# A recurrent layer with gated experts: input side two tiles ahead, evacuations in halves, one bank for all small transposes

## The chip, the cores and the metric

The kernel runs on one core of one Trainium2 chip, as one program on that core alone. The metric is the time of an execution on the device in microseconds (us). Five engines work from queues of their own, each strictly in order, and wait for one another by semaphores: TensorE (PE, and its weight loads PEld), VectorE (DVE), ScalarE (ACT), GpSimd (POOL) and SyncE (SP, which issues most transfers).

## The reference, cut to what matters

Input x has 32 sequences of 256 tokens with 128 features. All is float32.

```python
xn = layernorm(x) * ln_w + ln_b
u  = xn @ Ws.T + bs + xn @ Wi.T + bi             # 16 states
h  = tanh(h @ A.T + u_t)                         # a scan over the 256 tokens of a sequence
x1 = layernorm(x + (H @ Wo.T + bo) * sigmoid(xn @ Wg.T + bg) + x)
scores = softmax(x1 @ gate_w.T)                  # 8 experts
idx = top_k(scores + gate_b, 2); weight = scores[idx]
expert(v) = silu((v @ w1 + b1) * (v @ w3 + b3)) @ w2 + b2        # 128 -> 176 -> 128
out = layernorm(x1 + sum of weight * expert_idx(x1) + shared_expert(x1))
```

## The kernel before, in words

**Tiles and slots.** The 256 tokens of a sequence are cut into 16 tiles of 16 steps; a tile holds 16 tokens of each of the 32 sequences, 512 rows. A tile's u for all 512 rows is one bank of PSUM (`pu`). A step of the recurrence is one small product on TensorE (`aT` with the 32 columns of the state before, L996) and one tanh on ScalarE (L534). The steps are numbered n = 0 to 255, and all other work is hung on these numbers, the slots: every engine walks through the same loop over n from BEGIN to END and issues what the tables put at that n. Slots below 0 and above 255 have no step. A slot has no duration of its own; it is over on an engine when that engine's instructions are through.

**What is hung on a tile.** The table `AT` gives, for tile k, the offset from slot 16 k of: the load of x, its moments on VectorE (`in_stats`), the reciprocal root on GpSimd (`in_rstd`, a power of -0.5), the normalization on ScalarE (`in_norm`), four transposes into the bank `pm` (`xnT`) and their evacuation by one activation over 512 columns, the gate product (`gate`, `gate_too`) and its tanh, the product for u (`u`, `u_too`); after the tile's 16 steps the output product (`ho`), its gating on VectorE (`og`), the transposes back (`ogT`), the residual (`x1`) with its moments, root and norm, the transposes `x1T` (in `pu`) with their evacuation, a second copy of x1 (`second`), and the router's `logits` in `pm`.

**Routing.** The table `ROUTE` does the same for each pair of tiles: softmax and top two on VectorE in parts (`top` to `take`), the rank of each row within its expert by products with a triangle of ones (`rank`, in `pm`), the row's place in an expert's region of a buffer in HBM (`place`), and its weight (`weigh`). Then GpSimd scatters the rows of x1 to `xs` by 16 indirect transfers a pair, one a slot (L453).

**Pages and units.** The 16 tiles form two halves of 8. When a half is routed, `table` computes which 256-row pages of `xs` belong to which expert, SP writes a page of zeros behind each of the 8 regions (`pads`, L345 to L350), and 39 pages are worked off. SP loads each page's rows (`xp`, L362) and its expert's weights (`wp`, L367) four slots ahead. A page goes through the stages T (transposes into the bank `pt`), xT (evacuation), w3a, w1a, wb (products up), t3a and t3b (bias on ScalarE), za and zb (gating on VectorE), silu, down and down_too, out (weighting on VectorE) and send (two indirect scatters to `ys` on GpSimd, L460). The shared expert is worked off in the same way, two halves a tile. Pages and shared halves are called units; each has a start slot (`lay_out_units`), and one of three tables of offsets (SPARSE, MIXED, DENSE) gives its stages, pushed later where a buffer of the unit before isn't free (`lay_out_stages`).

**Order and ends.** First-half pages start at slot 158 and run beside the recurrence to its end and some slots further; the second half's start at slot 286, one a slot. When all pages of a half are done, each of its tiles is summed (`SUM_AT`): SP loads a tile's two partial rows from `ys`, VectorE adds them and the shared part (`yb`) and takes moments, GpSimd the root, ScalarE normalizes, SP stores. First-half sums stand every fourth slot among the second half's pages; the last eight follow at the end. In slots without other TensorE work before the first page, `keep_busy` issues two products of constants whose result nobody reads.

In the code, `P`, `Q`, `E`, `TOK` and `PAGE` are 128, 4, 8, 512 and 256.

## Time and profile before

| | us |
|---|---|
| runs shown, median (lowest to highest) | 829.69 (828.91 to 832.62) |
| the profiled execution's own time | 827.45 |
| its span, first to last instruction | 825.7 |
| first and last tanh of the recurrence begin | 19.0 and 501.3 |
| mean granted TensorE clock, share of 2.4 GHz | 0.823 |

The profile is of one execution, taken by the hardware's profiler. A time is counted from the first instruction. In rows by line, "x16" is the count of instructions, then come the busy time in us and the mean length of one in ns, then the engine's idle time ahead of them and what ended it. Matmuls are pipelined and their ends are modelled. A granted clock of 1.00 is 2.4 GHz, 0.50 is 1.2 GHz.

### The profile page before, as it was taken

How to read it: one execution, taken by the hardware profiler on the slowest of the kernel's cores; microseconds unless marked ns; L12 is line 12 of the kernel's file. 1: busy time of each engine (PE TensorE's matmuls, PEld its weight loads, DVE VectorE, ACT ScalarE, POOL GpSimd, SP SyncE). 2: the span in 40 equal slices, each digit the busy share in tenths (PEclk: the TensorE clock that was granted, in tenths of full speed). 3: DMA queues.
4: the chain of work that ended last, by engine and by line, in shares of the span. 5: the costliest groups of instructions: out<-in, count | busy, mean ns of one | idle time of the engine just before them, and what ended most of it. 6: DMA issues, size and time to landing. Idle time of an engine off the chain costs nothing.

```text
span 825.7 us, 11143 instructions
## 1 busy us (share of the span) xinstructions
PE 556.4 (67%) x2919; PEld 449.7 (54%) x2919; DVE 341.3 (41%) x1395; ACT 342.9 (42%) x850; POOL 347.5 (42%) x418
## 2 busy tenths in 40 slices
PE   4998877977756776677777765677386766676600
PEld 2576665765635666666766664665265545564500
DVE  4336253463622353326232532454133334443364
ACT  2554353543412434343434333443154444454423
POOL 1112626245170225542553146546545444454632
PEclk9998897987956898997777879998698888878855
DMA  4700101011023404161221213331275556543152
GB/s 106 222 14 18 42 20 49 29 36 43 13 92 102 116 14 134 33 180 56 74 80 46 77 48 90 109 115 53 86 208 168 169 168 191 166 150 120 33 212 93
DMA packets 49188, 77.94 MB, mean 94 GB/s; under 512 B 11439, under 2 KB 27834, under 8 KB 49127
## 3 DMA queue, kind: packets, MB, share of 16 engines
q1 hardware_dynamic: 40028, 60.30, 24.9%
q0 software_dynamic: 9088, 16.94, 6.3%
q8 instruction: 24, 0.39, 0.2%
q14 instruction: 38, 0.30, 0.1%
q10 hardware_dynamic: 10, 0.00, 0.0%
HBM read 51.08 MB, written 27.96 MB: 96 GB/s over the span
## 4 chain that ended last, share of the span: by engine, by line
PE 40%; issue 16%; DVE 16%; ACT 11%; DMA 6%; SPq 6%; another core or an unknown queue 3%; POOL 2%; DVEq 1%; ACTq 0%; POOLq 0%
PE py L975 6%; PE py L976 5%; PE pu L996 5%; PE p L963 5%; PE p L958 4%; PE ph L968 4%; ACT hid L526 3%; DMA weights<-ys 3%; DVE z L803 2%; PE pu L918 2%; DMA ys<-yp,xp 2%; ACT xn L501 2%; ACT t3b L519 2%; ACT yn L501 2%
## 5 line engine op out<-in xcount | busy, mean ns | idle before, releaser
L460 POOL DMA_INDIRECT ys<-yp,xp x156 | 154.2, 988 | 200.0 <-DVE yp L819 152.1
L534 ACT ACTIVATE hT<-pu,bu 16x32 f32<-16x32 f32 x256 | 78.5, 307 | 246.2 <-PE pu L996 193.8
L453 POOL DMA_INDIRECT xs<-x,place_i x128 | 125.6, 981 | 49.9 <-issue 34.8
L996 PEld LDWEIGHTS pu<-hT,aT 128*128 128x128 f32 x512 | 98.1, 216 | 80.4 <-ACT hT L534 56.6
L975 PE MATMUL py<-wp,hid 128*128 128x128 f32 x312 | 74.5, 326 | 67.3 <-ACT hid L526 38.3
L526 ACT ACTIVATE hid<-z 128x512 f32<-128x512 f32 x110 | 69.2, 629 | 119.0 <-DVE z L803 104.0
L996 PE MATMUL pu<-hT,aT 128*128 128x32 f32 x512 | 99.5, 283 | 28.1 <-ACT hT L534 17.6
L975 PEld LDWEIGHTS py<-wp,hid 128*128 128x128 f32 x312 | 57.0, 222 | 85.2 <-issue 64.6
L798 DVE SCALAR_TENSOR_TENSOR z<-p,wp,t3a 128x256 f32<-128x256 f32 x78 | 37.5, 480 | 142.3 <-ACT t3a L514 93.3
L963 PE MATMUL p<-xpT,wp 128*128 128x256 f32 x156 | 58.7, 464 | 49.4 <-DVE z L798 46.8
L976 PE MATMUL py<-wp,hid 128*128 128x128 f32 x312 | 70.3, 313 | 0.0
L963 PEld LDWEIGHTS p<-xpT,wp 128*128 128x128 f32 x156 | 33.1, 227 | 60.8 <-DVE z L798 51.8
L968 PE MATMUL ph<-xpT,wp 128*128 128x256 f32 x156 | 55.5, 442 | 13.8 <-DVE z L803 10.0
L958 PE MATMUL p<-xpT,wp 128*128 128x256 f32 x156 | 54.8, 437 | 7.6 <-ACT t3a L514 4.8
L976 PEld LDWEIGHTS py<-wp,hid 128*128 128x128 f32 x312 | 56.7, 227 | 0.0
L819 DVE TENSOR_TENSOR yp<-py,xp 128x256 f32<-128x256 f32 x78 | 32.3, 415 | 49.9 <-PE py L976 28.7
L564 ACT ACTIVATE xpT<-pt 128x256 f32<-128x256 f32 x78 | 29.3, 376 | 45.4 <-remote 22.6
L975 PE MATMUL py<-weights,hid 128*128 128x128 f32 x128 | 36.2, 373 | 17.7 <-ACT hid L526 15.2
L803 DVE SCALAR_TENSOR_TENSOR z<-ph,wp,t3b 48x256 f32<-48x256 f32 x78 | 37.0, 474 | 23.7 <-ACT t3b L519 13.0
L439 POOL TENSOR_TENSOR ve_in<-mv_in,eps 128x4 f32<-128x4 f32 x16 | 3.4, 210 | 101.3 <-DVE mv_in L642 101.1
L798 DVE SCALAR_TENSOR_TENSOR z<-p,weights,t3a 128x256 f32<-128x256 f32 x32 | 15.2, 475 | 70.2 <-ACT t3a L514 44.5
L968 PEld LDWEIGHTS ph<-xpT,wp 128*128 128x128 f32 x156 | 32.2, 224 | 21.4 <-DVE z L803 11.2
(187 smaller groups left out, 1053.0 us busy)
## 6 DMA issues: line engine op xcount, KB each, us to landing
wp<-packed SPq DMA_DIRECT2D x78, 320.0 KB
xp<-xs SPq DMA_DIRECT2D x78, 130.0 KB
weights<-ys SPq DMA_DIRECT2D x16, 512.0 KB, 4.3
xt<-in_L_attn_x SPq DMA_DIRECT2D x16, 256.0 KB, 3.1
out<-yn SPq DMA_DIRECT2D x16, 256.0 KB, 2.4
packed<-weights SPq DMA_DIRECT2D x1, 2560.0 KB, 10.1
ys<-yp,xp POOLq DMA_INDIRECT x156
xs<-pad SPq DMA_DIRECT2D x18, 130.0 KB
```

The source lines that it names most:

```text
L453: g.indirect_dma_start(out=xs[chunk_of(k)][:, :], out_offset=bass.IndirectOffsetOnAxis(ap=place_i[b % (NE // 2)][:, c, t * Q + q:t * Q + q ...
L460: g.indirect_dma_start(out=ys[:, :], out_offset=bass.IndirectOffsetOnAxis(ap=xp[j % NX][:, h, DEST:DEST + 1].bitcast(int32), axis=0), in_= ...
L526: nc.scalar.activation(hid[u % NH][:, :], z[u % 2][:, :], ACT.Silu).then_inc(hid_ready, 1)
L534: nc.scalar.activation(hT[k % 2][0:N, c], pu[k % 2][0:N, c], ACT.Tanh, bias=bu[:, 0:1]).then_inc(h_ready, 1)
L798: nc.vector.scalar_tensor_tensor(out=z[u % 2][:, 0:PAGE], in0=p1[:, 0:PAGE], scalar=packed_of(u)[:, BIAS:BIAS + 1], in1=t3a[u % 2][:, :], ...
L803: nc.vector.scalar_tensor_tensor(out=z[u % 2][0:REST, PAGE:2 * PAGE], in0=ph[0:REST, 0:PAGE], scalar=packed_of(u)[0:REST, BIAS + 2:BIAS + ...
L958: nc.tensor.matmul(p3[:, 0:PAGE], w[:, W3A:W3A + P], src, start=True, stop=True).then_inc(w3_ps, 1)
L963: nc.tensor.matmul(p1[:, 0:PAGE], w[:, W1A:W1A + P], src, start=True, stop=True).then_inc(w1_ps, 1)
L968: nc.tensor.matmul(ph[:, 0:PAGE], w[:, WB:WB + P], src, start=True, stop=True).then_inc(wb_ps, 1)
L975: nc.tensor.matmul(o, hid[u % NH][:, h * P:(h + 1) * P], w[:, W2A:W2A + D], start=True, stop=False)
L976: ins = nc.tensor.matmul(o, hid[u % NH][:, PAGE + h * P:PAGE + (h + 1) * P], w[:, W2B:W2B + D], start=False, stop=True)
L996: nc.tensor.matmul(pu[k % 2][:, step_cols(t)], aT[:, :], before, start=False, stop=True, skip_group_check=True).then_inc(h_ps, 1)
```

## The change

- Tables of offsets: the parts of a tile's input side stand 1 (u) to 24 (moments) slots earlier than before, and begin more than two tiles ahead of its steps; the routing parts stand two or three slots apart where they stood one apart; the stages of SPARSE and MIXED are spread over 14 and 11 slots, where the last was 9 and 7; DENSE is shortened to 4.
- First pages start at slot 202 (158 before), second-half pages at 314 (286). The shared halves of the last four tiles are held back until after the last step and interleaved there with 10 late pages (15 before).
- Activations over 512 columns (`xnT_out`, `gate_out`, `x1T_out`) and the four of `in_norm` and of the output's normalization go in parts over successive slots.
- `x1T` (before in `pu`), ranks and counts (before in `pm`) use the bank `pt` of the pages' transposes; `transposer_free` waits until it is read, and the layout (`HELD`) moves a page's transposes past these.
- Units' instructions of one slot are issued unit by unit, not stage by stage; in VectorE's queue `out` stands ahead of the gating.
- More buffers for xnT, gth, x1T, xt, xpT, yo and yn (which take x's buffers at the end); 8 tiles of x1 rows, not 10; waits for scatters by pair, not by half.
- The second copy of x1 becomes a transfer from SP. A sum's parts stand in four slots, its load two slots ahead (one before), its store is issued by ScalarE. The last sums stand two slots apart, not one.
- `keep_busy` is gone.

```diff
-    AT = dict(load=-40, in_stats=-14, in_rstd=-13, in_scale=-12, in_norm=-11, in_norm_too=-10, xnT=-8, xnT_out=-7, gate=-6, gate_too=-5,
-              gate_out=-4, u=-4, u_too=-3, ho=16, ho_too=17, og=18, ogT=20, x1=21, mid_rstd=22, mid_norm=24, x1T=25, x1T_out=26,
-              second=27, logits=29, logits_out=30, shared=26)
-    ROUTE = dict(top=31, tanh=32, exp=33, score=34, best=35, take=36, rank=37, place=38, weigh=39, count=39, table=40, scatter=40)
-    PAD_AT, PAGE_AT = 41, 46
+    AT = dict(load=-48, in_stats=-38, in_rstd=-36, in_scale=-30, in_norm=-27, xnT=-19, xnT_out=-17, gate=-14, gate_out=-11, u=-5,
+              ho=16, og=19, ogT=21, x1=23, mid_stats=24, mid_rstd=25, mid_norm=29, second=31, x1T=32, x1T_out=34,
+              logits=40, logits_out=42, shared=37)
+    ROUTE = dict(top=44, tanh=46, exp=48, score=50, best=52, take=54, rank=57, place=59, weigh=60, count=60, table=61, scatter=62)
+    PAD_AT, PAGE_AT = 63, (90, 74)
...
-    SPARSE = dict(zip(STAGES, (0, 0, 1, 2, 3, 2, 3, 4, 4, 5, 6, 7, 8, 9)))
-    MIXED = dict(zip(STAGES, (0, 1, 2, 2, 3, 3, 3, 4, 4, 4, 5, 5, 6, 7)))
-    DENSE = dict(zip(STAGES, (0, 1, 2, 2, 2, 3, 3, 3, 3, 3, 4, 4, 4, 5)))
+    SPARSE = dict(zip(STAGES, (0, 0, 1, 2, 3, 3, 4, 5, 6, 8, 10, 11, 13, 14)))
+    MIXED = dict(zip(STAGES, (0, 1, 3, 3, 4, 4, 5, 5, 6, 7, 9, 9, 10, 11)))
+    DENSE = dict(zip(STAGES, (0, 0, 1, 1, 1, 1, 1, 1, 1, 1, 3, 3, 3, 4)))
...
+    HELD = [(STEPS * k + AT["x1T"], STEPS * k + AT["x1T_out"] + 1) for k in range(TILES)]
+    HELD += [(STEPS * k + ROUTE["rank"], STEPS * k + ROUTE["place"]) for k in range(1, TILES, 2)]
+    HELD += [(STEPS * k + ROUTE["count"], STEPS * k + ROUTE["table"]) for k in LAST]
...
+                while any(a < slot["T"] + step and slot["T"] < b or a == slot["T"] for a, b in HELD):
+                    slot["T"] += 1
...
-                k = summed(n, -1)
+                k = summed(n, -2)
...
-                k = summed(n, 3)
-                if k is not None:
-                    sp.wait_ge(normed["out"], TURN[k] + 1)
-                    sp.dma_start(ov[k], yn[TURN[k] % 2][:, :, :].rearrange("p q d -> p (q d)")).then_inc(out_stored[TURN[k] % 2], 16)
+                k = event("second", n)
+                if k is not None:
+                    sp.wait_ge(normed["mid"], k + 1)
+                    sp.dma_start(x1_rows(k, 1), x1_rows(k, 0)).then_inc(second_copied, 16)
...
-                    nc.scalar.activation(xnT[:, :], pm[:, :], ACT.Identity, scale=lnw, bias=lnb).then_inc(xnT_ready, 1)
+                for h in range(2):
+                    cols = slice(h * PAGE, (h + 1) * PAGE)
+                    k = event("xnT_out", n, h)
+                    if k is not None:
+                        act.wait_ge(xnT_ps, k + 1)
+                        ins = nc.scalar.activation(xnT[k % 2][:, cols], pm[:, cols], ACT.Identity, scale=lnw, bias=lnb)
...
+            def transposer_free(n):
+                wait(pe, x1T_ready, sum(STEPS * k + AT["x1T"] < n for k in range(TILES)))
+                wait(pe, place_ready, sum(STEPS * (2 * b + 1) + ROUTE["rank"] < n for b in range(TILES // 2)))
+                counts = sum(STEPS * k + ROUTE["count"] < n for k in LAST)
+                wait(pe, table_step, TABLE * (counts - 1) + 1)
+                wait(pe, xpT_ready, sum(slot["T"] < n for slot, unit in zip(SLOT, UNITS) if unit[1] == "page"))
...
-                    keep_busy()
```

## Rows read from the trace of the kernel before

**Rows 1.** Busy time by stage: stretch and length in us, engines' busy us, PEclk, DMA, GB/s

```profile
0.00:19.00 19.00, 6.82 (x22) 4.65 (x23) 8.25 (x38) 4.64 (x9) 3.74 (x24) 1.00 0.35 91
19.00:257.30 238.30, 186.85 (x1004) 139.30 (x1002) 104.25 (x518) 102.09 (x286) 87.85 (x111) 0.84 0.18 56
257.30:501.60 244.30, 177.77 (x940) 156.12 (x941) 97.27 (x405) 101.60 (x265) 98.73 (x113) 0.83 0.28 81
501.60:563.20 61.60, 41.53 (x252) 34.85 (x253) 29.46 (x111) 27.10 (x57) 30.14 (x33) 0.94 0.33 96
563.20:598.60 35.40, 16.48 (x70) 13.27 (x69) 8.80 (x29) 7.23 (x15) 23.28 (x24) 0.71 0.25 77
598.60:783.30 184.70, 126.97 (x638) 101.50 (x636) 72.31 (x209) 87.13 (x191) 90.16 (x98) 0.83 0.51 153
783.30:825.70 42.40, 0.00 (x0) 0.00 (x0) 20.92 (x88) 13.06 (x32) 13.57 (x17) 0.50 0.42 148
```

**Rows 2.** The same for tile 2 and for the routing tile behind it

```profile
48.60:67.00 18.40, 16.58 (x102) 12.72 (x102) 7.67 (x30) 10.44 (x30) 2.54 (x5) 1.00 0.06 15
67.00:95.70 28.70, 21.30 (x117) 16.39 (x117) 15.70 (x90) 10.82 (x31) 14.92 (x19) 0.84 0.12 36
```

**Rows 3.** Timeline, a routing tile: start us, length, engine, line, instruction [idle before]

```profile
118.19 0.42 PE L996 MATMUL pu<-hT,aT 128*128 128x32 f32 x2
...
118.43 0.68 PE L958 MATMUL p<-x1T,weights 128*128 128x256 f32 x2
...
118.64 0.31 ACT L534 ACTIVATE hT<-pu,bu 16x32 f32<-16x32 f32 x1 [0.51 <-PE pu L996]
...
119.46 0.31 ACT L534 ACTIVATE hT<-pu,bu 16x32 f32<-16x32 f32 x1 [0.51 <-PE pu L996]
...
123.00 0.20 PE L930 MATMUL pm<-sel,tri 128*128 128x64 bf16 x1 [2.54 <-DVE held L714]
```

**Rows 4.** Stages of rows 1 with the silu of each unit (L526) alone: ACT busy (x)

```profile
257.30:501.60 244.30, 22.04 (x36) 0.83 0.28 81
501.60:563.20 61.60, 8.81 (x14) 0.94 0.33 96
```

**Rows 5.** Timeline, recurrence with pages, ScalarE

```profile
303.42 0.63 ACT L526 ACTIVATE hid<-z 128x512 f32<-128x512 f32 x1 [2.01 <-DVE z L803]
```

**Rows 6.** Timeline, between the halves' pages, GpSimd and SP

```profile
592.32 0.96 POOL L453 DMA_INDIRECT xs<-x,place_i  x1 [0.30 <-issue]
...
569.08 22.73 SPq L349 DMA_DIRECT2D xs<-pad  x8
595.57 0.35 SPq L362 DMA_DIRECT2D xp<-xs  x1
```

**Rows 7.** Timeline, the second half's pages

```profile
629.50 1.65 ACT L501 ACTIVATE yn<-yo,shift_out,rstd_out 128x128 f32<-128x128 f32 x4
...
639.73 0.31 SPq L397 DMA_DIRECT2D weights<-ys  x1
...
640.09 0.63 SPq L402 DMA_DIRECT2D out<-yn  x1
...
643.92 0.69 DVE L888 TENSOR_TENSOR ysum<-weights 128x512 f32<-128x512 f32 x1 [4.41 <-DMA weights<-ys]
...
647.08 1.22 PE L963 MATMUL p<-xpT,wp 128*128 128x256 f32 x2 [5.50 <-DVE z L798]
...
656.30 0.46 PE L975 MATMUL py<-wp,hid 128*128 128x128 f32 x2
...
658.91 0.46 PE L975 MATMUL py<-wp,hid 128*128 128x128 f32 x2
```

**Rows 8.** Groups of instructions by line: busy us, mean ns of one, idle before

```profile
L453 POOL DMA_INDIRECT xs<-x,place_i x128 | 125.6, 981 | 49.9 <-issue 34.8 <-DVE x L750 15.1
L982 PE MATMUL pt<-idle,ones 128*128 128x512 bf16 x112 | 37.8, 422 | 0.0
L442 POOL TENSOR_TENSOR rstd_in<-ve_in,neghalf 128x4 f32<-128x4 f32 x16 | 16.5, 1034 | 1.2
```

More of the change, by code:

```diff
@@ L75, in lay_out_units @@
         start = {}
-        for k in range(TILES):
+        for k in range(TILES - HELD_BACK):
             for g in range(2):
@@ L80, in lay_out_units @@
         for c in range(len(CHUNKS)):
[L81 removed]
+            lo = STEPS * LAST[c] + PAGE_AT[c]
             if c + 1 < len(CHUNKS):
[L83 to L95 removed]
+                hi = STEPS * LAST[c + 1] + PAGE_AT[c + 1]
+                chain = [n for n in range(lo, STEPS * TILES) if n not in start]
+                after = [n for n in range(max(lo, STEPS * TILES), hi) if n not in start]
+                early = PAGES[c] - LATE
+                for i in range(early):
+                    start[chain[i * len(chain) // early]] = ("page", j, c)
+                    j += 1
+                shared = [("shared", k, g) for k in range(TILES - HELD_BACK, TILES) for g in range(2)]
+                units = len(shared) + LATE
+                for i in range(units):
+                    if i * LATE // units < (i + 1) * LATE // units:
+                        what = ("page", j, c)
+                        j += 1
+                    else:
+                        what = shared.pop(0)
+                    start[after[i * len(after) // units]] = what
+            else:
+                for n in range(lo, lo + PAGES[c]):
+                    start[n] = ("page", j, c)
+                    j += 1
         return [(n, *start[n]) for n in sorted(start)]
@@ L127, in lay_out_stages @@
             slots.append(slot)
+            if kind == "page":
+                pages.append(slot)
         return slots
@@ L133, in stage, with units_at @@
         return [u for u, slot in enumerate(SLOT) if slot[what] == n]
+    def units_at(n, *whats):
+        return [u for u, slot in enumerate(SLOT) if any(slot[what] == n for what in whats)]
     def pages_at(what, n):
@@ L208, in rnn_gate_moe_block @@
         xn = sb("xn", [P, Q, D])
-        xnT = sb("xnT", [D, TOK])
-        gth = [sb(f"gth{i}", [D, TOK]) for i in range(2)]
+        xnT = [sb(f"xnT{i}", [D, TOK]) for i in range(2)]
+        gth = [sb(f"gth{i}", [D, TOK]) for i in range(NG)]
         hT = [sb(f"hT{i}", [P, TOK]) for i in range(2)]
@@ L214, in rnn_gate_moe_block @@
         x1 = sb("x1", [P, NE * 2 * Q, ROW])
-        x1T = [sb(f"x1T{i}", [D, TOK]) for i in range(3)]
+        x1T = [sb(f"x1T{i}", [D, TOK]) for i in range(NS)]
         yb = [sb(f"yb{k}", [P, Q, D]) for k in range(TILES)]
@@ L534, in _ @@
                     nc.scalar.activation(hT[k % 2][0:N, c], pu[k % 2][0:N, c], ACT.Tanh, bias=bu[:, 0:1]).then_inc(h_ready, 1)
[L535 to L536 removed]
+                for q in range(Q):
+                    k = event("in_norm", n, q)
                     if k is not None:
                         wait(act, xnT_ps, k)
[L539 removed]
@@ L978, in down, with first_after @@
                     ins.then_inc(down_ps, 1)
-            def keep_busy():
-                for _ in range(2):
-                    nc.tensor.matmul(pt[:, :], ones[:, :], idle[:, :], start=True, stop=True)
-            first_page = UNITS[UNIT_OF_PAGE[0]][0]
-            worked = {n for n in range(first_page) if any(stage(what, n) for what in ("w3a", "w1a", "wb", "down", "down_too"))
-                      or any(event(what, n) is not None for what in ("xnT", "gate", "gate_too", "u", "u_too", "ho", "ho_too", "ogT", "x1T", "logits"))}
+            def first_after(what, then, k):
+                return sum(STEPS * i + AT[what] < STEPS * k + AT[then] for i in range(TILES))
+            def transposer_free(n):
[4 more added lines that the diff above has]
+                wait(pe, xpT_ready, sum(slot["T"] < n for slot, unit in zip(SLOT, UNITS) if unit[1] == "page"))
             for n in range(BEGIN, END):
```

283 lines of the change are left out of this document (143 added, 140 removed).

## The prediction

> **What bounds the kernel now.** I read the busy time by stage first [rows 1]. The cuts are: first recurrence step (19.0), first pages (257.3), last step (501.6), last routing weights (563.2), first page of the second half (598.6), last scatter (783.3). No engine is full: over the seven stages TensorE is busy some 555 us of 825.7, every other under 350. So the time is not an amount of work; it is queues that stand in order behind one another's results. Each stage shows its own form.
>
> *Recurrence without pages (238 us).* Tile 2, which has every kind of work but no routing, took 18.40 us at full clock; the next, with routing, 28.70 us [rows 2]. The bare slot is short: from one tanh to the next 0.82 us, with one product beside it [rows 3]. What makes a routing tile long is seen in the same group: the rank products stand on TensorE one slot after the selection that feeds them, TensorE waited 2.54 us, and the recurrence stood behind.
>
> *Recurrence with pages (244 us).* 36 units (pages and shared halves) in 244.3 us, 6.8 us each [rows 4]. A page costs TensorE only 2.61 us where nothing waits (two starts of the down product, 656.30 and 658.91 [rows 7]). The loss is lockstep: ScalarE stood 2.01 us for the second half of z of its own slot [rows 5], with the next tanh behind.
>
> *After the last step (324 us).* 61.6 us with 14 units, 4.4 us each [rows 1, 4]; 35.4 us in which the pads and the last scatters run and TensorE works 16.5 us; 184.7 us for the second half's 39 pages, 4.7 us a page; 42.4 us of sums. In the 184.7 us VectorE waits for the partial sums of the first half: a load went out at 639.73, VectorE had it at 643.92 after a wait of 4.41 us, and TensorE stood 5.50 us behind [rows 7]. There are eight such sums, each beside four pages that alone would take 10.4 us.
>
> **The change, stage by stage.** An item is 0.43 us of TensorE at 2.4 GHz: a page is six (three up, two down halves, one pair of transposes), 2.61 / 6. A shared unit is five.
>
> *Setup.* xnT, gate and u keep their order ahead of step 0, but tile 1's norm and transposes now stand there too: a root (1.03 us [rows 8], some 1.3 with its addition), four activations (1.65 us [rows 7]) and one item, most of it in present waits. 19 becomes 20 us (19 to 22.4).
>
> *Slots 0 to 201, no pages (12.6 tiles).* Pages started at slot 158 and now start at 202. A tile holds 21 items (xnT, ogT, x1T one each; gate, u, ho, logits two each; ten shared), 9.0 us, and 16 steps of 0.42 us on TensorE [rows 3]: 15.7 us if it never waited. Producers now stand two or more slots ahead of consumers: take 54, rank 57, place 59; rstd 25, norm 29. So waits like the 2.54 us go. The 512-wide activations no longer hold up a tanh; their halves are three more instructions a tile, each with a fixed part under the 0.31 us of a whole tanh [rows 3], so under 1 us, in ScalarE's gaps. Two slots of a tile are crowded (ho, x1T, wb, down in slot 0; logits, wb, down in slot 8), about 2 us each. Bounds: 15.7 us a tile from below; from above the present mean of a plain and a routing tile, (18.4 + 28.7) / 2 = 23.6. I take 18.5, the row of tile 2, since routing then falls into gaps as the other work does there: 12.6 x 18.5 = 234 us (198 to 297). The second copy of x1 leaves VectorE for a transfer from SP; there it waits for the norm of slot 29 while SP stands at 31, and the page loads behind it are needed no sooner than slot 36: nothing.
>
> The 112 constant products cost 37.8 us of TensorE [rows 8], nearly all beside a tanh: taking them out gives nothing directly. They also kept TensorE busy; that is a rival below.
>
> *Slots 202 to 255, with pages.* By the layout 28 pages and 3 shared units come through here. TensorE: 28 x 2.61 + 3 x 2.2 + 54 x 0.42 + 3.4 tiles x 9 items x 0.43 = 115 us. GpSimd: a scatter is 0.98 us and about 0.28 us of issue [rows 8]; 52 of pages and 32 of x1, 84 x 1.26, and four roots: 111 us. Both are nearly full. Bounds: 115 from below; from above the present 6.8 us a unit, 31 x 6.8 = 211 us. The same TensorE sum for the present stage gives about 155 of 244 us, a factor of 1.57. Now w3a, t3a, za, silu and down stand a slot or more apart, but not everywhere: where a page's transposes give way to x1T or the ranks in the shared bank, its stages fall into one slot again (six of 29 pages). I take 1.28, midway between 1 and 1.57: 147 us.
>
> *Routing of the last tile.* 45 slots with 14 units and two unfinished ones. GpSimd: 20 scatters of pages and 16 of x1, 36 x 1.26 = 45 us; TensorE 16 x 2.5 + 4 = 44. I take 52 us (45 to 61.6). Then the eight pads, 22.73 us on SP, and the last 16 scatters, done at 592.32; the first load left at 595.57 [rows 6]. That path stays. Two pages of the first half are now loaded only behind the pads, some 6 us more of work, while fewer late pages stand between the last scatters: 38 us for 35.4. Together 90 us (80 to 97).
>
> *The second half's pages.* The load of a sum stands two slots ahead, no longer one. SP can't run far ahead: the weights of a page four slots on wait for the down product of the page seven before it, which in the new layout ends in SP's own slot; before, one slot later. So the load leaves about two slots, 5.5 us, ahead of its use, against 4.2 us from issue to VectorE [rows 7]; before, it left in the slot of its use. Most of the eight waits go. Late next is ScalarE: 2.6 us a page in step with the others, and per sum 1.65 us of normalization and 0.63 us for the store that moves there (its price on SP [rows 7]), over four pages: 3.2 us a page. GpSimd has 2 x 1.26 a page and a root a sum, 2.9 us. 32 x 3.2 + 7 x 2.6 = 121 us, and some 9 us for sums whose scale waits for a root behind GpSimd's scatters: 130 us (102, which is 39 x 2.61, to 184.7).
>
> *Sums at the end.* Load, VectorE, GpSimd, VectorE in a chain as now; yo has three buffers, but the scale still waits for the root: 42 us.
>
> Sum: 20 + 234 + 147 + 90 + 130 + 42 = 663 us against the span of 825.7. The profiled run itself took 827.45, 1.75 more than its span, and the median shown, 829.69, is 2.2 above that: 667 us.
>
> **A rule against it.** The granted clock is 1.00 in tile 2, 0.84 in the routing tile [rows 2], 0.94 with 14 units and 0.71 in the 35.4 us where TensorE mostly waits [rows 1]: it goes with gaps. By the rows, 21 items and 16 steps leave TensorE busy 15.7 of 18.5 us, so the first stretch stays up without the constant products: 234 us. The Trainium skill ("TensorE: Matmul & The Clock Gate", section "Loop structure matters more than you think") says that waits between products, not their number, let the clock fall, and the constant products fill such waits. By that rule, taken alone, the stretch could run at 1.2 GHz, and twice 15.7 us a tile make 396 us.
>
> **The rivals.**
> 1. *The page stage is no denser.* GpSimd's scatters of x1 come one a slot between those of pages, yp's five buffers fill, VectorE waits, and all with it. For: GpSimd and TensorE are both nearly full. Against: the present 2.01 us waits are of another kind. At 6.8 us a unit: 667 + 64 = 731 us.
> 2. *The sums wait as before*, so that the earlier load doesn't do what it says: SP's page loads hold it. For: they hold it now. Against: the wait they stand in ends a slot sooner. 184.7 for 130: 722 us.
> 3. *Better.* The slots run close to TensorE's sum, 16.5 us a tile (208) and 122 us with pages: 616 us.
> 4. *Slower than before: the clock.* Without the constant products TensorE works at 1.2 GHz throughout and bounds each stage with twice its sum: 396 + 230 + 88 + 38 + 204, and 62 for both ends, 1018, as a run 1022 us. It decides from the point where 163 of these 355 us are lost, 46% of the way. Against: TensorE is denser in every stage than now, where the long stages have 0.83.
>
> **How the numbers follow.** Forecast 0.60, rivals 0.15, 0.07, 0.11 and 0.05; 0.02 for no change. The likeliest time is 667 us, its own range 630 to 705. To leave out no more than 2 in 10 the range reaches to rivals 1 and 2 above, and towards 3 below: 612 to 740 us. A change under 0.5%, 4 us, can't be told from none here. Faster 0.93, same 0.02, slower 0.05.
>
> **What would show it.** Right: the last tanh near 400 us; routing tiles within 2 us of the others; rank products without a wait; 28 pages between slots 202 and 255 in about 150 us; VectorE's waits for the partial sums under 10 us in the second half's pages; the first load of that half some 32 us after the last routing weights; clock above 0.85 until the last step. Wrong: tiles of 24 us in the first stretch; ScalarE's tanh behind a page's evacuation as now; yp's scatters named in VectorE's waits; VectorE over 4 us at each sum; or long stretches at 0.50.

## The result, and the profile after

The changed kernel took 761.28 us, median of 10 runs (758.0 to 775.3), the kernel before 828.48 us (821.6 to 837.51) beside it: a ratio of 0.92, 95% interval 0.9155 to 0.9244. It is faster, by 67 us and not by the 163 forecast: 667 was predicted, with a range of 612 to 740, and the time lies outside that range. The profiled execution took 765.33 us, its span is 763.5.

The view by stage answers to [rows 1]; the cuts are the landmarks of the prediction's sum (first step, step 202, last step, last routing weights, first page of the second half, last scatter). Columns as there.

```profile
0.00:17.90 17.90, 7.85 (x25) 5.22 (x25) 10.45 (x55) 7.12 (x16) 6.12 (x28) 1.00 0.26 62
17.90:284.80 266.90, 215.25 (x1115) 175.49 (x1115) 123.71 (x627) 131.48 (x393) 94.56 (x123) 0.77 0.25 73
284.80:437.10 152.30, 117.57 (x667) 101.28 (x668) 59.25 (x209) 70.45 (x191) 82.66 (x90) 0.85 0.40 115
437.10:508.60 71.50, 51.46 (x296) 42.03 (x296) 37.19 (x168) 28.48 (x61) 40.69 (x43) 0.83 0.28 81
508.60:549.00 40.40, 15.79 (x65) 13.35 (x64) 9.35 (x31) 7.11 (x15) 18.93 (x21) 0.62 0.33 103
549.00:718.20 169.20, 122.90 (x643) 97.37 (x641) 71.45 (x209) 87.50 (x192) 94.33 (x99) 0.88 0.53 162
718.20:763.50 45.30, 0.00 (x0) 0.00 (x0) 20.95 (x88) 13.29 (x32) 12.92 (x16) 0.50 0.39 145
```

Against the terms of the sum, with the kernel before cut at the same landmarks:

| stage | forecast | before | after | after less forecast |
|---|---|---|---|---|
| setup | 20 | 19.0 | 17.9 | -2.1 |
| slots 0 to 201 | 234 | 345.3 | 266.9 | +32.9 |
| slots 202 to 255 | 147 | 137.1 | 152.3 | +5.3 |
| last step to last routing weights | 52 | 61.8 | 71.5 | +19.5 |
| to the first page of the second half | 38 | 35.2 | 40.4 | +2.4 |
| second half's pages | 130 | 185.4 | 169.2 | +39.2 |
| sums | 42 | 41.9 | 45.3 | +3.3 |

Three terms make 92 of the 100 us that were missed. Tiles 4 to 8 show the first of them, and answer to [rows 2]:

```profile
86.89:104.83 17.94, 16.33 (x103) 13.45 (x103) 12.70 (x76) 10.94 (x32) 4.89 (x8) 0.90 0.07 19
104.83:133.75 28.92, 22.39 (x94) 18.57 (x94) 9.32 (x37) 11.13 (x33) 16.15 (x19) 0.65 0.21 63
133.75:151.70 17.95, 16.37 (x104) 13.47 (x104) 12.69 (x76) 10.80 (x32) 5.13 (x8) 0.90 0.08 20
151.70:176.10 24.40, 17.75 (x94) 14.62 (x94) 9.22 (x37) 11.13 (x33) 15.87 (x19) 0.79 0.22 71
176.10:192.91 16.81, 15.23 (x104) 11.96 (x104) 12.79 (x77) 10.81 (x32) 4.29 (x7) 1.00 0.03 9
```

Plain tiles take 17 to 18 us, a little under the 18.5 forecast. The routing's VectorE work now falls into these even tiles (76 instructions), and costs them nothing. The odd tiles 5 and 7 stay long, though they have fewer instructions on TensorE and VectorE and as many on ScalarE. Only GpSimd has more, 16 us: it scatters x1 there. It isn't the wait that the prediction blamed either. The rank products waited 10.1 us in all before and don't wait any more (first fence before, second after):

```profile
L930 PE MATMUL pm<-sel,tri 128*128 128x64 bf16 x8 | 1.7, 211 | 10.1 <-DVE held L714 7.6 <-DVE held L712 2.5
```

```profile
L979 PE MATMUL pt<-sel,tri 128*128 128x64 bf16 x8 | 1.6, 200 | 0.0
```

The timeline of tile 5 shows what that looks like (bracket: idle before, and what ended it).

```profile
108.30 0.42 PE L1048 MATMUL pu<-hT,aT 128*128 128x32 f32 x2 [0.21 <-issue]
...
108.56 0.96 POOL L486 DMA_INDIRECT xs<-x,place_i  x1 [0.30 <-issue]
...
109.82 0.96 POOL L486 DMA_INDIRECT xs<-x,place_i  x1 [0.31 <-issue]
110.76 0.31 ACT L567 ACTIVATE hT<-pu,bu 16x32 f32<-16x32 f32 x1 [1.80 <-remote]
...
114.69 0.63 PE L1048 MATMUL pu<-hT,aT 128*128 128x32 f32 x2 [0.67 <-issue]
114.87 0.95 POOL L486 DMA_INDIRECT xs<-x,place_i  x1 [0.30 <-issue]
...
117.90 0.31 ACT L567 ACTIVATE hT<-pu,bu 16x32 f32<-16x32 f32 x1 [2.04 <-remote]
```

A step's product starts at 108.30 and by its length is over at 108.72. ScalarE has been free from 108.96, and its tanh starts at 110.76; a few steps on, 117.90 follows a product of 114.69. In [rows 3] 0.45 us lay between a product's start and its tanh. Meanwhile GpSimd issues one scatter every 1.26 us without a pause. "Remote" says that the view found no instruction on the core whose end explains the wait: that is the row to stop at. The longest group of these in the whole profile is the tanh's (us in total, times, longest):

```profile
ACT hT L567 <- remote: 48.8, 15, 7.3
```

All 64 of them, 200 us together, stand on ScalarE and VectorE, before instructions that read a product of TensorE. The kernel before had 27 of the same kind, 95 us.

The same is seen on SP. Its rows answer to [rows 6]:

```profile
514.62 23.03 SPq L381 DMA_DIRECT2D xs<-pad  x8
538.40 0.35 SPq L395 DMA_DIRECT2D xp<-xs  x1
...
542.95 0.33 SPq L395 DMA_DIRECT2D xp<-xs  x1
```

and GpSimd's last scatter of x1 starts at 531.05. In the second half's pages VectorE's sum of the partial rows, which stood 37.4 us for its loads before, doesn't wait any more; GpSimd's waits come to the front:

```profile
L932 DVE TENSOR_TENSOR ysum<-weights 128x512 f32<-128x512 f32 x8 | 5.4, 674 | 0.0
```

```profile
POOL ve_out L472 <- DVE mv_out L690: 29.7, 6, 6.5
POOL ys L493 <- DVE yp L863: 20.5, 6, 9.0
```

(The second fence: waiting instruction, what it waited for, us in total, times, longest.)

### The profile page after: what moved, and what is told of

Read it like the earlier page. It is cut to its first block, busy times and chain, and to the rows that moved or that the text cites. A ratio compares the mean times of both kernels' runs of the same rounds, so it can differ in the third digit from the quotient of the medians.

```text
span 763.5 us, 11224 instructions
## 1 busy us (share of the span) xinstructions
PE 530.8 (70%) x2807; PEld 434.7 (57%) x2807; DVE 332.4 (44%) x1378; ACT 345.4 (45%) x898; POOL 350.2 (46%) x418
## 4 chain that ended last, share of the span: by engine, by line
PE 44%; issue 21%; ACT 12%; another core or an unknown queue 9%; DVE 6%; SPq 3%; POOL 3%; DVEq 1%; DMA 1%; ACTq 1%; POOLq 0%
PE pu L1048 9%; PE py L1024 5%; PE p L1012 5%; PE p L1007 4%; PE py L1025 4%; PE ph L1017 4%; ACT hT L567 3%; ACT hid L558 2%; PE pt L1117 2%; PE pm L967 2%; ACT xn L533 2%; PE pu L1075 2%; ACT t3b L551 2%; PE pm L1100 1%
## 5 line engine op out<-in xcount | busy, mean ns | idle before, releaser
L1048 PEld LDWEIGHTS pu<-hT,aT 128*128 128x128 f32 x512 | 105.5, 233 | 96.5 <-ACT hT L567 62.8
L1048 PE MATMUL pu<-hT,aT 128*128 128x32 f32 x512 | 107.9, 300 | 53.7 <-ACT hT L567 36.5
L1024 PE MATMUL py<-wp,hid 128*128 128x128 f32 x312 | 72.6, 318 | 25.1 <-DVE yp L863 20.5
L1024 PEld LDWEIGHTS py<-wp,hid 128*128 128x128 f32 x312 | 55.9, 216 | 37.7 <-DVE yp L863 27.6
L1025 PE MATMUL py<-wp,hid 128*128 128x128 f32 x312 | 67.1, 301 | 0.0
L1007 PE MATMUL p<-xpT,wp 128*128 128x256 f32 x156 | 54.7, 436 | 10.2 <-ACT xpT L605 4.8
L472 POOL TENSOR_TENSOR ve_mid<-mv_mid,eps 128x4 f32<-128x4 f32 x16 | 3.2, 202 | 127.1 <-DVE mv_mid L690 127.1
L1117 PE MATMUL pt<-ident,xp 128*128 128x128 f32 x156 | 34.1, 304 | 39.3 <-DMA xp<-xs 21.3
L551 ACT ACTIVATE t3b<-ph,wp 48x256 f32<-48x256 f32 x78 | 36.7, 470 | 54.6 <-remote 33.1
L1012 PE MATMUL p<-xpT,wp 128*128 128x256 f32 x156 | 54.8, 437 | 8.6 <-DVE z L842 7.4
L847 DVE SCALAR_TENSOR_TENSOR z<-ph,wp,t3b 48x256 f32<-48x256 f32 x78 | 37.0, 474 | 45.5 <-ACT t3b L551 23.3
L1025 PEld LDWEIGHTS py<-wp,hid 128*128 128x128 f32 x312 | 54.1, 217 | 0.0
L546 ACT ACTIVATE t3a<-p,wp 128x256 f32<-128x256 f32 x78 | 36.4, 467 | 30.9 <-PE p L1007 14.1
L1117 PEld LDWEIGHTS pt<-ident,xp 128*128 128x128 f32 x156 | 20.9, 158 | 46.2 <-issue 23.9
```

What stands on the lines that cost most here:

```text
L551: nc.scalar.activation(t3b[u % 2][:, :], ph[REST3:REST3 + REST, 0:PAGE], ACT.Identity, bias=bias_of(u, 3, REST, REST3)).then_inc(t3b_ready, 1)
L1007: nc.tensor.matmul(p3[:, 0:PAGE], w[:, W3A:W3A + P], src, start=True, stop=True).then_inc(w3_ps, 1)
L1012: nc.tensor.matmul(p1[:, 0:PAGE], w[:, W1A:W1A + P], src, start=True, stop=True).then_inc(w1_ps, 1)
L1024: nc.tensor.matmul(o, hid[u % NH][:, h * P:(h + 1) * P], w[:, W2A:W2A + D], start=True, stop=False)
L1025: ins = nc.tensor.matmul(o, hid[u % NH][:, PAGE + h * P:PAGE + (h + 1) * P], w[:, W2B:W2B + D], start=False, stop=True)
L1048: nc.tensor.matmul(pu[k % 2][:, step_cols(t)], aT[:, :], before, start=False, stop=True, skip_group_check=True).then_inc(h_ps, 1)
```

## The experiments

Each is an edit of the changed kernel unless it says otherwise. Ratios are to the kernel before in the same job; the changed kernel, run again without an edit, had 0.9288 (0.9201 to 0.9376) beside e5, e6 and e7.

**e1_spread.** Theory 1 from here on: indirect scatters that GpSimd issues without a pause hold up the other engines.

```diff
-                found += [(b, i) for i in range(4 * Q) if n == first + i // rate]
+                found += [(b, i) for i in range(4 * Q) if n == (first + i // rate if closes(b) else first + 2 * i)]
```

> One edit: the 16 scatters of x1 of a pair of tiles stand one every two slots, no longer one a slot; only the two pairs that close a half keep two a slot. Theory 1: while GpSimd issues indirect scatters without a pause, results of the other engines reach their waiters late from about the fifth scatter of such a run on; with a pause after each it doesn't come to that. Then the long routing tiles 5, 7 and 9 (28.9, 24.4 and 26.8 us beside 17.9) fall to under 20 us, slots 202 to 255 lose some 15 of 152 us, and the median falls from 761 to 720 to 735 us. Rival 1: each scatter has its own price for the others, wherever it stands: the even tiles grow by what the odd ones lose, and the median stays within 5 us. Rival 2: it is VectorE's routing chain that makes these tiles long, not the scatters: tiles 5, 7 and 9 stay over 24 us.

Ratio 0.896 (0.8884 to 0.9037), against 0.92: some 2.5% less, 20 us where theory 1 gave 26 to 41. The timeline shows why the edit was weak. GpSimd isn't held by slots; it runs ahead until a root or a weight stops it. The scatters came in groups of six and seven, 1.27 us apart, behind each root. Inconclusive between theory 1 and rival 1.

**e2_ladder.** Scatters added where there were none.

```diff
+        LADDER = {4: (4, 1), 6: (8, 1), 8: (12, 1), 10: (12, 0)}
...
+                many, lands = LADDER.get(tile, (0, 0))
+                if 1 <= at <= many:
...
+                    rows = lane if lands else beyond
+                    g.indirect_dma_start(out=spare[turn[0] if lands else 0][:, :],
+                                         out_offset=bass.IndirectOffsetOnAxis(ap=rows[:, 0:1], axis=0),
+                                         in_=pad[:, 0, 0:D], in_offset=None, bounds_check=P - 1, oob_is_err=False)
...
```

> Work is added: dummy indirect scatters of a 128-row tile of zeros to rows of HBM that nobody reads, one a slot, in plain tiles without any scatter of their own: 4 in tile 4, 8 in tile 6, 12 in tile 8, and 12 in tile 10 whose indices lie past the bound, so that nothing is moved. These tiles take 17.9, 18.0, 16.8 and 18.0 us now. Theory 1 (a run without pause holds up the others from about its fifth scatter): tile 4 under 19, tile 6 at 20 to 23, tile 8 at 23 to 28 us. Rival 1 (a price for each scatter): the excess is in proportion, about 0.6 us a scatter: 20.3, 22.8 and 24 us. Rival 2 (scatters aren't the cause): all stay within 1 us. If it is the data that lands, tile 10 stays at 18; if it is GpSimd's making of the transfer, tile 10 is as long as tile 8.

One run, 805.45 us. Tiles 4, 6, 8 and 10 by windows:

```profile
90.53:107.48 16.95, 15.34 (x103) 12.07 (x104) 12.68 (x76) 10.95 (x32) 4.13 (x7) 1.00 0.02 6
136.18:160.42 24.24, 16.68 (x92) 13.84 (x93) 12.96 (x76) 10.91 (x32) 8.41 (x12) 0.72 0.05 17
188.84:215.87 27.03, 18.99 (x94) 16.25 (x93) 13.02 (x76) 10.91 (x32) 13.55 (x17) 0.68 0.13 37
244.95:273.51 28.56, 18.37 (x93) 15.86 (x93) 16.54 (x92) 10.91 (x32) 15.26 (x19) 0.67 0.04 8
```

Four scatters cost nothing (GpSimd, ahead of its slots, issued them at the end of tile 3; tiles 3 and 4 together took 36.3 us, 35.8 in the profile of the unedited kernel). The longer groups ran ten in a row, joined to the last ones of x1, and cost 6 and 10 us. Twelve whose indices lie past the bound cost as much as twelve that land, so it isn't the bytes: in the run of ten GpSimd's queue moved 0.14 MB there and 0.66 MB with those that land, in 320 packets each. Whether it is GpSimd's making of the transfer or its packets isn't parted by this run. Rival 1 and rival 2 fall; 0.6 us for each scatter would have shown at four.

**e8_kinds.** What on GpSimd does it: ten memsets, ten plain transfers, seven indirect scatters that wait for every second step, and ten indirect scatters in a row.

```diff
+                if n == 14:
...
+                    for i in range(10):
+                        g.memset(filler[:, :], 0.0).then_inc(lanes_made, 1)
...
+                if n == 30:
+                    g.wait_ge(h_ready, n)
+                    for i in range(10):
+                        g.dma_start(spare[i][:, :], pad[:, 0, 0:D]).then_inc(spare_done, 16)
+                if 46 <= n < 60 and n % 2 == 0 or n == 62:
+                    g.wait_ge(h_ready, n)
+                    for i in range(10 if n == 62 else 1):
...
```

> Work of four kinds is added to GpSimd's queue ahead of the first scatter of x1, where tiles take 17 to 19.4 us: ten memsets of 512 columns in a row (falls into tile 1), ten plain transfers of 128 rows to HBM in a row, issued by GpSimd (tile 2), seven indirect scatters that wait for every second step (tile 3), ten indirect scatters in a row (tile 4). Theory 1 (a run of indirect scatters without pause holds up the others): tile 4 grows by 3 to 8 us with all three compute engines idle at once some 7 to 10 us into the run; tile 3 by less than 1.5. If any busy GpSimd does it, tile 1 grows as well; if any transfer that GpSimd makes does it, tile 2 does; if only indirect ones, neither. Rival (a price for each scatter): tile 3 grows by 4 us and tile 4 by 6.

One run. Tiles 0 to 4 by windows:

```profile
18.13:35.79 17.66, 13.33 (x45) 11.20 (x46) 2.56 (x13) 7.90 (x25) 4.29 (x7) 1.00 0.83 200
35.79:53.64 17.85, 14.67 (x53) 12.42 (x54) 5.05 (x23) 7.96 (x24) 7.23 (x14) 1.00 0.46 154
53.64:68.18 14.54, 13.35 (x80) 9.89 (x80) 5.85 (x25) 9.48 (x29) 7.75 (x15) 1.00 0.21 62
68.18:89.18 21.00, 19.16 (x93) 15.98 (x93) 9.33 (x37) 10.95 (x34) 11.42 (x13) 0.76 0.19 61
89.18:116.66 27.48, 21.00 (x102) 17.82 (x103) 12.99 (x76) 11.07 (x32) 13.66 (x18) 0.69 0.16 47
```

Memsets and plain transfers leave their tiles as they were, but a group of these lasted only 5.8 and 5.6 us, so of longer ones this says nothing. (The clock of 1.00 in the first two rows is no reading: the clock's records begin at 52.0 us in this profile, and two products of 256 columns follow each other 0.57 us apart in these tiles, 0.30 in the third.) Seven scatters apart cost 1.6 to 3.1 us: 21.0, where the unedited kernel's two profiles have 19.4 and 17.9, and the first three of the ten fall into this tile too. Ten in a row cost 10 us (27.5 against 17 to 18), two more than the most expected. Same instructions, some 0.2 to 0.4 us each with a pause and 1.0 without: theory 1 holds.

**e5_paced.** The scatters of x1 really spread, by a wait on the recurrence.

```diff
                 for b, i in scatters(n):
+                    if n < STEPS * TILES:
+                        g.wait_ge(h_ready, n)
                     scatter_in(b, i)
```

and in `scatters` one every second slot; two in three slots for the pair that closes the first half.

> The run e1_spread didn't spread: GpSimd's queue is held by the roots and not by the slots, and the scatters still came in groups of six and seven without pause. Here each scatter of x1 waits for a step of the recurrence: one every two steps, one every one and a half for the pair that closes the first half; after the last step they are as before, unpaced. Theory 1 (a run of more than about five scatters without pause holds up all others): no such run before slot 202, tiles 5 to 10 sum to under 118 us (132.9 now; six plain tiles would be 107), tile 11 falls from 35.4 to under 25, the stretch to slot 202 from 267 to under 245 us, and the median is 20 to 35 us under that of the unedited kernel in the same job. Rival 1 (a price for each scatter): tiles 5 to 10 stay within 4 us of 132.9. Rival 2: scatters that end later hold the buffers of x1 and the first pages, and what tiles 5 to 11 gain is given back behind slot 202.

Ratio 0.8684 (0.8614 to 0.8755), 723.04 us against 771.59 unedited: 48 us, more than expected. The stretch to slot 202, and tiles 5 to 7:

```profile
17.16:248.95 231.79, 204.32 (x1115) 166.15 (x1115) 123.67 (x627) 130.97 (x393) 95.32 (x123) 0.84 0.26 76
103.73:125.82 22.09, 20.26 (x94) 17.15 (x94) 9.32 (x37) 11.04 (x34) 11.21 (x15) 0.69 0.25 75
125.82:143.75 17.93, 16.34 (x104) 13.43 (x104) 12.70 (x76) 10.80 (x32) 10.56 (x14) 0.90 0.15 45
143.75:160.56 16.81, 14.99 (x94) 11.69 (x94) 9.21 (x37) 10.92 (x33) 10.23 (x14) 1.00 0.19 60
```

Tiles 5 to 10 sum to 112.5 us (136.6 unedited), tile 11 took 20.6 (35.8). Up to the last step nothing was given back: slots 202 to 255 took 140.4 (155.1). Rivals 1 and 2 fall.

**e13_before.** The same wait in the kernel before, but for the pairs that close a half.

> The kernel before the change with one edit of its own: its scatters of x1, but for the two pairs that close a half, wait for the recurrence's steps, one every two, as in e5_paced. If the long routing tiles of the kernel before (28.5 and 28.6 us for tiles 5 and 7) were made by its ranks' waits, as the prediction read them, they stay over 25 us and the median within 5 us of before. If they were made by the run of scatters as well, they fall to 20 to 23 us, tile 9 from 43.6 to under 35, and the median by 10 to 25 us; then part of the gain forecast for spreading the routing was never there to be had by it.

Ratio 0.9768 (0.968 to 0.9855), 18 us. Tiles 5 and 7 took 23.3 and 23.5 us, where they had 28.5 and 28.6; tile 9, with a closing pair that the edit leaves as it is, stayed at 43.4, where under 35 was expected. So of the 9 us by which a routing tile stood above a plain one (19.5) in the kernel before, five were the run of scatters; the other four are what is left, the routing and the spaced scatters together.

**e4_constant.** The constant products back, in the 42 slots before slot 202 that have no other product.

```diff
+                if 0 <= n < first_page and n not in worked:
...
+                    transposer_free(n)
+                    keep_busy()
```

> One part undone: products of constants whose result nobody reads, two in each of the 42 slots before slot 202 that have no other work for TensorE (the kernel before had 56 such slots). Theory of the clock: without them the granted clock fell to 0.77 in slots 0 to 201 (0.85 there before), and this is part of the 33 us by which that stretch is longer than forecast: with them the clock is over 0.85 and the stretch falls from 267 to under 255 us, the median to under 752. Rival: the clock falls because TensorE is held up in the odd tiles, and the products are issued in slots that have little to fill: clock within 0.03 and median within 4 us.

Ratio 0.906 (0.9002 to 0.9117), against 0.92 in another job. The stretch to slot 202 fell to 254.3 us at 0.85, as the theory of the clock had it: 12.6 us less than in the first profile of the changed kernel, 17.3 less than in the second. The first four tiles of the changed kernel, then of this one:

```profile
17.90:86.90 69.00, 58.17 (x268) 47.19 (x269) 23.12 (x101) 36.13 (x111) 9.64 (x17) 0.73 0.38 105
```

```profile
17.73:75.81 58.08, 56.74 (x314) 35.90 (x317) 22.86 (x101) 35.94 (x111) 9.68 (x17) 1.00 0.45 123
```

11 us of it are there, where the least other work stands, with 46 more recorded products.

**e7_pads.** SP writes the pads only when the half's scatters have landed.

```diff
                 sp.wait_ge(table_ready, c + 1)
+                for b in range(FIRST[c] // 2, LAST[c] // 2 + 1):
+                    sp.wait_ge(xs_scattered[b], PAIR_DONE)
```

> One wait is added: SP writes the eight pads of a half only when the last scatters of x1 of that half have landed. The pads of the second half took 23.0 us on SP beside these scatters. Theory: a pad costs SP 1.1 us by itself (the last two, behind the last scatter, took that), and the rest is SP's own instructions held up during the scatters' run: the eight then take 9 us, and the first load of the second half goes out within 3 us of where it did, some 34 us behind the last routing weights. Rival: 23 us is the price of eight pads: the first load goes out 12 to 20 us later, and the whole is that much longer.

```profile
555.56 8.19 SPq L383 DMA_DIRECT2D xs<-pad  x8
564.51 0.35 SPq L397 DMA_DIRECT2D xp<-xs  x1
...
569.04 0.33 SPq L397 DMA_DIRECT2D xp<-xs  x1
```

Eight pads take 8.19 us, not 23.03: SP's own instructions are held up by the scatters as well. The first load of the second half left 40.2 us behind the last routing weights (34.3 after the change, 35.4 in its second run), five or six later and not three; far from the rival's 12 to 20. The whole took 790.81 us in its one run, 19 above the unedited kernel; 12 of these stand ahead of the last step, where the same wait holds the first half's pads.

**e9_half, e10_sums, e6_root: the second half's pages.** One scatter a page left out, so that half of those partial rows stay zero (one run); the first half's sums moved to the end (one run); the root of a sum one slot later on GpSimd:

```diff
...
+                    if j >= BASE_PAGE[1]:
+                        break
```

```diff
+    for i in range(CHUNKS[0]):
+        SUM_AT[FIRST[0] + i] = max(SUM_AT[k] for k in range(FIRST[1], TILES)) + 2 * (i + 1) if i == 0 else SUM_AT[FIRST[0] + i - 1] + 2
...
```

```diff
-                k = summed(n, 2)
+                k = summed(n, 3)
                 if k is not None:
                     rsqrt("out", TURN[k], eps1)
...
```

> Work is left out: of the two scatters of each page of the second half the second isn't made, so half of those partial rows stay zero (they are zeroed early by 32 plain transfers from SP, in slots 20 to 51, which lengthens the first tiles somewhat). Theory: the second half's pages, 170 us where 130 were forecast, are long because two scatters a page keep GpSimd issuing nearly without pause: with one, the stretch from the first transposes of that half to the last scatter falls to 120 to 140 us. Rival: VectorE's and ScalarE's work and the sums set it: it stays over 155 us.

> One part is moved: the first half's eight sums no longer stand among the second half's pages but behind the last sums, two slots apart. The 39 pages then run with no sum beside them. The forecast had 2.61 us for a page without a sum and 3.2 with one. If the pages alone go at TensorE's pace: 102 to 110 us for the stretch (some 168 now), and then the sums were mis-sized at 60 us instead of 28. If the scatters hold the pages up: 125 to 145 us, and sums and scatters share the miss. If sums cost nothing there: over 155 us. The end grows by eight sums at about 5 us, 40 us.

> One edit in the sums: their root on GpSimd, the scale, the normalization and the store stand one slot later, so that GpSimd has the scatters of one more page ahead of the root and waits less for VectorE's moments with scatters queued behind it. Theory: in the second half's pages GpSimd waited 29.7 us for moments in six waits, and behind each wait the scatters of four pages came as a run of eight without pause, which held up the other engines by 1 to 4 us: waits under 15 us, runs of eight gone, the stretch of these pages down from 170 to 150 to 160 us, median 10 to 20 us under the unedited kernel. Rival: these pages are bound by VectorE's and ScalarE's work for the sums: the stretch stays within 5 us and the waits only change place.

The stretch in each of the three, in this order:

```profile
562.10:693.10 131.00, 109.56 (x643) 88.06 (x641) 70.61 (x209) 86.26 (x191) 53.63 (x60) 0.96 0.63 193
```

```profile
547.80:698.60 150.80, 116.39 (x643) 95.82 (x641) 52.64 (x121) 75.22 (x160) 81.60 (x83) 0.91 0.50 142
```

```profile
564.90:719.60 154.70, 118.45 (x643) 96.00 (x641) 71.13 (x208) 86.00 (x188) 91.92 (x97) 0.90 0.58 177
```

With one scatter a page the 39 pages and eight sums take 131.0 us: the second scatter of each page alone is worth 38 us, where 39 were missed. Without sums they take 150.8, between the two last bounds given: the sums are 18, where the forecast had 28 for them. The two can't be added, as each was taken out with the other in place. The root one slot later takes GpSimd's 29.7 us of waiting for moments to 0.2, and the runs of eight scatters behind each such wait become mostly runs of two to six; the stretch falls by 13 us against the second run of the unedited kernel (167.6). Over the whole, 0.919 (0.9116 to 0.9264) beside 0.9288 can't be told apart.

**e12_half, e14_late, e3_second: the last tile's routing.** Half the first-half pages' scatters left out (as in e9_half, with `j < BASE_PAGE[1]`; one run); the 18 late units started at slot 286; the second copy of x1 on VectorE again:

```diff
-                after = [n for n in range(max(lo, STEPS * TILES), hi) if n not in start]
+                after = [n for n in range(STEPS * TILES + 30, hi) if n not in start]
```

```diff
-                    sp.dma_start(x1_rows(k, 1), x1_rows(k, 0)).then_inc(second_copied, 16)
...
+                    nc.vector.tensor_copy(x1_rows(k, 1), x1_rows(k, 0)).then_inc(second_copied, 16)
```

> Work is left out: of the two scatters of each page of the first half the second isn't made, so half of those partial rows stay zero (they are zeroed early by 32 plain transfers from SP). The changed kernel otherwise. Question: what makes the stretch from the last tanh to the last routing weights 71.5 us where 52 were forecast. Theory: the scatters, 20 of pages beside 16 of x1 without a pause: with ten fewer the stretch falls to under 60 us, and slots 202 to 255 from 152 to under 135. Rival: the chain of the last tile stands behind the units' own work on the other engines, 16 of them in 45 slots: the stretch stays over 66 us while slots 202 to 255 shorten.

> One line of the layout: the ten late pages and eight held-back shared halves start at slots 286 to 313, behind most of the last tile's chain, and no longer at 256 to 313 beside it; the changed kernel otherwise. Theory: the last tile's own chain (output product, norm, routing) needs far less than 71.5 us, and what stretches it are the units that stand between its parts in the queues: the stretch from the last tanh to the last routing weights falls under 55 us. What the units then cost falls beside the pads and the last scatters, where TensorE worked 21 of 46 us; the gap to the first page of the second half grows from 40 to 50 or 60 us, and the median stays within 10 us. Rival: the chain's own waits set it: it stays over 64 us.

> One part undone: the second copy of x1 is made by VectorE again, in its slot, and not by a transfer that SP issues. Theory: after the last step SP stood from 439.1 to 458.4 us at the copy of tile 15, behind the norm of that tile, with page loads queued behind it; without it these loads go out up to 19 us sooner, TensorE's wait of 21 us for the last first-half page stays (it stands behind the pads), and the stretch from the last tanh to the last routing weights (71.5 us) falls to about 62: the median falls by 6 to 12 us from 761. Rival: the loads of that time are not what the end of the routing waits for (pages have three or more in hand), and VectorE's copies, some 1 us each in 16 tiles, cost as much as they save: within 4 us.

From last step to last weights: 67.1 us in e12_half (slots 202 to 255: 134.0), 55.8 in e14_late, 68.5 in e3_second. Without an edit there it took 68.9 to 76.4 us in the other runs, so the first and the last are hardly told from nothing. The 16 us of e14_late are the units that stand between the parts of the chain; in the kernel of e11_all the same line is worth 11 (e15_all_late, 64.5 against 75.6). The scatters of x1 are left out in none of these: 17 in a row, 13 of them of x1, start at 459.46 us in the changed kernel, and VectorE stands 15.2 us there for a product. But in e5_paced no run of scatters in this stretch, save one at its very end, is longer than six, and it took 72.2 us, so these runs alone don't make it long. What e14_late gains there it pays back: the gap grew to 49.4 us and the second half's pages to 182.6 (48.5 and 170.3 in e15_all_late, 30.7 and 154.8 without the line), ratio 0.9244 (0.9194 to 0.9295). e3_second as a whole is the same as the changed kernel, 0.917 (0.9097 to 0.9243); its rival was right.

**e11_all, e15_all_late.** e5_paced, e6_root and e4_constant together; then with e14_late's line as well.

> Three edits together on the changed kernel: the scatters of x1 wait for the recurrence's steps (as in e5_paced), the root of a sum stands one slot later (e6_root), and products of constants fill the free slots before slot 202 (e4_constant). If the gains are of separate places they add up: 0.868 of the kernel before by the first, about 0.015 less by the constants and 0.008 less by the root, 0.84 to 0.85. Rival: with the scatters paced the clock is up anyway, and the constants add nothing or stand in the way: 0.86 to 0.875.

> The same line in the kernel of e11_all. There the stretch was 75.6 us and the gap to the first page of the second half 30.7. Theory: under 55 and 40 to 50, the ratio to the kernel before 0.82 to 0.84 (0.837 without). Rival: the units come too late for the second half's first pages and the whole is slower, 0.84 to 0.86.

e11_all: 691.96 us, ratio 0.8368 (0.8317 to 0.8419): the fastest here, and a little better than the parts added up. Its profile has 42 waits put down to "remote", 94 us in all, where the changed kernel had 64 and 200. e15_all_late: 0.8473 (0.8423 to 0.8524), on its rival's side. The stages of e11_all up to the second half's pages:

```profile
17.50:231.30 213.80, 199.18 (x1199) 144.33 (x1197) 123.65 (x627) 130.69 (x394) 95.37 (x123) 0.98 0.28 82
231.30:368.10 136.80, 113.19 (x669) 99.82 (x670) 59.51 (x210) 70.27 (x190) 75.34 (x82) 0.90 0.48 140
368.10:443.80 75.70, 54.00 (x293) 45.33 (x291) 37.36 (x166) 28.39 (x61) 47.69 (x52) 0.84 0.28 82
443.80:474.40 30.60, 14.67 (x68) 11.66 (x66) 9.38 (x30) 7.11 (x15) 19.66 (x21) 0.67 0.38 112
474.40:629.20 154.80, 118.83 (x643) 95.45 (x642) 70.88 (x208) 85.89 (x188) 91.72 (x97) 0.91 0.60 183
```

Tiles 5 to 10 take 16.8 to 16.9 us each, routing or not.

## Why the prediction was wrong, step by step

*Setup, 20.* 17.9 us: two under, and one under its lower bound.

*Slots 0 to 201, 234.* Wrong by 33 us, and by two errors. The first: the row of tile 2 (18.40 us, [rows 2]) was right for tiles without scatters (17 to 18 us), but the prediction blamed the 28.70 of the tile behind it on the ranks' wait of 2.54 us ([rows 3]), and gave GpSimd's 14.92 us in that very row no part in it. The waits of the ranks went, as planned, and the odd tiles stayed long; e13_before shows five of those nine us to be the scatters. These stayed, and pacing them takes 40 us off the stretch (271.6 to 231.8 in one job). That 231.8 is so near to 234 is luck: the second error is in it, and with both mended (e11_all) the stretch took 213.8, since most of its tiles take 13 to 17 us, under the 18.5 taken. The step "the first stretch stays up without the constant products" failed: 0.77 was granted, not over 0.85, and 0.73 in the first four tiles, which were never costed apart. The rule of the Trainium skill that the prediction weighed ("TensorE: Matmul & The Clock Gate", section "Loop structure matters more than you think") points the right way there: tiles 0 to 3 fell from 69.0 to 58.1 us when their gaps were filled. Rival 4 read it for the whole kernel and gave 1022; its share here is 13 to 18 us (e4_constant against the two profiles of the changed kernel; 18 from e5_paced to e11_all).

*Slots 202 to 255, 147.* 152.3: right as a size, and in part by luck. The factor of 1.28 stood for crowded slots; with the scatters of x1 paced the stage took 140.4, with half the pages' scatters 134.0, so 12 to 18 us of it are a cost that the prediction didn't have.

*Routing of the last tile, 52.* Wrong: 71.5, outside its bounds of 45 to 61.6. The sum added GpSimd's and TensorE's work as if each engine had only to be busy enough; but the units stand in the queues between the parts of a chain that waits part by part. With the units moved behind most of it, it took 55.8 (e14_late), and 64.5 in the kernel of e11_all. What the rest above 52 is stays open.

*The gap, 38.* 40.4, and the first load 34.3 us behind the weights, 32 forecast. But "eight pads, 22.73 us on SP" ([rows 6]) is no price of pads: they take 8.19.

*The second half's pages, 130.* Wrong by 39. The step on the sums' loads was right: VectorE's 37.4 us of waits are gone. "GpSimd has 2 x 1.26 a page, 2.9 us", under ScalarE's 3.2 and so hidden, is the step that failed: those scatters do fit into their own queue, but one of the two a page costs 38 us in the others'. The rate of 3.2 us a page isn't refuted: with half of the scatters the stretch took 131.0, though the sums measured 18 us and not the 28 in it.

*Sums, 42.* 45.3: right within three. *The second copy, "nothing"*: right on the whole; SP did stand from 439.05 to 458.39 behind the last norm, a wait that was not foreseen, with page loads behind it.

Of the rivals, 1 came nearest in size (731) but for another stage; 2 and 3 didn't happen; 4 did in small. Rival 1 named GpSimd's scatters, but by way of full buffers; none had a price that GpSimd's instructions put on other engines. Of the signs of being wrong, "tiles of 24 us in the first stretch" came, and the last tanh was at 437.1, not near 400. Of the signs of being right there came the rank products without a wait, no waits for the partial sums, and the first load 34.3 us behind the weights.

## What to carry to other kernels

An engine that is half busy can still be the bound, if its instructions hold up the others: look for stretches in which waits end "remote" on several engines at once, and ask which engine alone goes on. Here 95 us of such waits stood in the trace of the kernel before. Pace GpSimd's indirect scatters by waits on the consumer's progress, since a place in the order of issue alone doesn't space them. Cost a long tile by comparing it with one that lacks a single kind of work, not by its most visible wait.

## What the runs showed of the hardware that was not expected

Indirect scatters of 128 rows, 1.26 to 1.29 us apart on GpSimd, cost nobody anything in a run of four, and hold up TensorE and SP in runs of ten, with ScalarE and VectorE behind TensorE's products: 9 to 11 us into three such runs of e2_ladder all three compute engines stood idle at once, for 3.9 to 5.6 us. Scatters whose indices are all out of bounds do the same, with a fifth of the bytes and as many packets. SP needs 23.03 us for what takes 8.19 without them. Plain transfers and memsets from GpSimd, in groups of under 6 us, did not do it.

The waits called "remote" stand before readers of a product of TensorE (all 64 in the changed kernel, 41 of 42 in e11_all; a product whose record is missing would be named so too). So it is these products, or the word of them, that come late. Which of the two, and why, was not found. The Trainium skill ("NOTIFIC — the notification-queue block", section "Overflow: three behaviours, one of which stalls the engine") says that the block which writes the records of a profile can press back on the engines that make them. No run here shows whether that takes part, since each time came with the span and clock of a recorded execution.
